# Layer 1's context sums in 16-bit halves, with paired 64-row projection terms, in a two-layer gated cross-attention kernel

**Trace summary.** The page is one execution under the profiler, slowest core; times in us unless marked ns, Lnnn a source line. Parts: engine busy times, 40 slices in busy tenths (PEclk is TensorE's granted clock), DMA queues, the critical chain, the costliest instruction groups (busy, mean ns, idle before and its releaser), DMA issues.

```text
span 133.9 us, 3914 instructions; the slowest of 8 cores (130.2 to 133.9 us)
## 1 busy us (share of the span) xinstructions
PE 120.5 (90%) x1485; PEld 90.7 (68%) x1485; DVE 95.6 (71%) x217; ACT 87.1 (65%) x185; POOL 90.9 (68%) x139
## 2 busy tenths in 40 slices
PE   6937998999998999799997999998999999999960
PEld 2213566877786779687986888886866866768750
DVE  0064879985788666389876989889966978596830
ACT  3045696597555879475277767568588988498820
POOL 8745558258998799887372760966065389789592
PEclk9995599999999999999999999999999999999998
DMA  3988999408500066200430036100000000001111
GB/s 83 170 238 275 278 295 317 147 2 206 149 2 5 2 175 191 104 5 0 130 110 0 0 89 206 60 7 0 0 0 0 7 2 0 5 0 39 34 32 42
DMA packets 6398, 11.41 MB, mean 85 GB/s; under 512 B 992, under 2 KB 2424, under 8 KB 6380
## 3 DMA queue, kind: packets, MB, share of 16 engines
q1 hardware_dynamic: 6380, 11.16, 29.1%
HBM read 10.70 MB, written 0.46 MB: 83 GB/s over the span
## 4 chain that ended last, share of the span: by engine, by line
PE 59%; DVE 9%; POOL 8%; ACT 8%; DMA 6%; issue 6%; SPq 2%; POOLq 1%; ACTq 0%; DVEq 0%
PE path_ps L382 23%; PE quad L382 20%; DMA ctf<-in_ctx_T 6%; PE quad L636 4%; PE quad L444 4%; DVE mx L1217 4%; POOL ln_rs L1493 2%; PE quad L617 2%; PE path_ps L465 2%; POOL p_lo L1504 2%; POOL ln_sh L1496 1%; ACT xn L875 1%; PE quad L512 1%; PE quad L641 1%; DVE ln_st L1189 1%
## 5 line engine op out<-in xcount | busy, mean ns | idle before, releaser
L1575 POOL TENSOR_TENSOR xres<-xres,lin 112x256 f32<-112x256 f32 x32 | 27.0, 845 | 8.5 <-ACT lin L971 7.0
L971 ACT ACTIVATE lin<-quad,cgS 112x256 f32<-112x256 f32 x32 | 13.4, 473 | 5.8 <-PE quad L382 5.7
L1504 POOL TENSOR_TENSOR p_lo<-pT,p_hi 125x896 f16<-125x896 f32 (+1 forms) x8 | 11.6, 1461 | 4.2 <-ACT p_hi L903 4.2
L875 ACT ACTIVATE xn<-xres,ln_sh,ln_rs 112x255 f32<-112x255 f32 (+1 forms) x16 | 9.6, 598 | 6.2 <-POOL ln_sh L1496 6.0
L382 PE MATMUL quad<-wexs_hi,xT_hi 128*112 128x512 f16 x32 | 12.4, 387 | 0.0
L382 PE MATMUL quad<-wexs_hi,xT_lo 128*112 128x512 f16 x32 | 12.1, 379 | 0.0
L382 PE MATMUL quad<-wexs_lo,xT_hi 128*112 128x512 f16 x32 | 12.1, 379 | 0.0
L1299 DVE TENSOR_REDUCE mx<-quad 112x8 f32<-112x896 f32 x8 | 8.6, 1087 | 3.4 <-PE quad L617 3.3
L1493 POOL TENSOR_TENSOR ln_rs<-ln_ve,cst 112x1 f32<-112x1 f32 x16 | 9.3, 579 | 2.4
L1307 DVE TENSOR_TENSOR p_lo<-pT,p_hi 112x896 f16<-112x896 f32 x8 | 9.9, 1245 | 1.3 <-ACT p_hi L960 1.3
L1490 POOL TENSOR_SCALAR ln_ve<-ln_mv 112x1 f32<-112x1 f32 x16 | 4.7, 291 | 8.7 <-DVE ln_mv L1192 7.9
(11 more groups left out here) (210 smaller groups left out, 448.6 us busy)
## 6 DMA issues: line engine op xcount, KB each, us to landing
wex<-in_w_exp SPq DMA_DIRECT2D x4, 512.0 KB, 6.2
keys<-in_ctx_n SPq DMA_DIRECT2D x4, 375.0 KB
lin<-in_w_lin SPq DMA_DIRECT2D x5, 256.0 KB, 6.1
last_ex<-in_last_rows SPq DMA_DIRECT2D x4, 256.0 KB, 7.5
ctf<-in_ctx_T SPq DMA_DIRECT2D x2, 375.0 KB, 7.1
wex<-in_ctx_T SPq DMA_DIRECT2D x2, 375.0 KB, 7.6
last<-in_last_rows SPq DMA_DIRECT2D x1, 516.0 KB, 8.0
wqk<-in_w_qk SPq DMA_DIRECT2D x1, 512.0 KB, 8.8
```

The lines of the kernel that those rows point to most:

```text
L875: act.activation(xn[b][:, 0:w], xres[:, b, 0:w], ACT.Identity, bias=ln_sh[b][:], scale=ln_rs[b][:])\
L971: act.activation(part[:, e, :], shared("EFHI"[j], b)[0:LQ, 0, n * D:(n + 1) * D], ACT.Identity, scale=cgS[b][:, e:e + 1]).then_inc(weighed ...
L1504: pool.tensor_tensor(p0(p_lo, b)[:, :, cs, :, 0:LQ].rearrange("p r c j q -> p r (c j) q"), p0T(b)[:, :, cs].rearrange("p r c (j q) -> p r ...
L1575: pool.tensor_tensor(xres[:, b], xres[:, b], part[:, e, :], ALU.add).then_inc(added.sem(b), 1)
```

**Starting point.**

| what | value |
|---|---|
| measured time | median 134.01 us (133.9 to 134.71, 3 runs) |
| profiled execution | 135.72 us, span of its slowest core 133.9 us |
| PE matmul busy | 120.5 us (90%) |
| DVE busy | 95.6 us (71%) |
| ACT busy | 87.1 us (65%) |
| POOL busy | 90.9 us (68%) |
| chain that ended last | PE 59%, DVE 9%, POOL 8%, ACT 8%, DMA 6%, issue 6% |
| DVE subtraction of f32 SBUF tiles to f16, 112x896 | 1245 ns each |
| ACT copy of f32 SBUF tiles to f16, 112x896 | 954 ns each |
| ACT copy, 128x224 | 348 ns each |

**Task.**

```python
x = x + tanh(g_xattn[0]) * cross_attention_4_heads(layernorm(x), ctx)          # layer 0
x = x + tanh(g_ffn[0])   * (layernorm(x) @ (W + lora).T + b)
# layer 1: one head, no scale
q = layernorm(x) @ Wq + bq;  k = ctx @ Wk + bk;  v = ctx @ Wv + bv
x = x + tanh(g_xattn[1]) * softmax(q @ k.T) @ v
x = x + tanh(g_ffn[1])   * (self_attention_16_heads(layernorm(x)) + top2_of_8_experts(layernorm(x)))
# x: (32, 112, 256) f32; ctx: (32, 375, 192) f32; all results in f32
```

**Patch.** The context rows, the exponentials, the sums and the projection weight are each split in two halves, so `sums1` becomes 18 f16 matmuls per element where 6 f32 ones stood, and `out1` 6 where 2 stood. ACT gets a high-half pass over each context (`ctxn_hi`), the weight (`wv1_split`) and the exponentials (`p1_hi`); DVE gets the low halves of these and of the sums. The exponentials are scaled by 16 and the sums by 1/16. In `project_k` and `project_v` the last term (low weights on the last 64 features) is contracted over 64 rows instead of 128, on the lower rows for one output and on the upper rows for the next. The order of all engines' instructions, of the loads, and of the PSUM turns is changed as well.

```diff
+        p1 = [[t[0:LKP, n * NKC * LQ:(n + 1) * NKC * LQ].rearrange("p (c q) -> p c q", c=NKC) for n in range(2)] for t in keys]
+        ctn2 = [[t[0:LKP, n * NKC * DN:(n + 1) * NKC * DN].rearrange("p (c d) -> p c d", c=NKC) for n in range(2)] for t in early]
+        wv1_hi, wv1_lo = pair("wv1s", [P, KD, D + 1])
...
+            def low_term(half, cs, ks, w, b):
+                r = slice(half * HD0, (half + 1) * HD0)
+                return lin_lo[r, w, 1, cs], (kvA[b][r, 2, ks], kvs[r, b, ks])[half]
...
                     for m in range(KD):
-                        end = mm(o[:, m, 0:LK], *terms[m][n], start=(n == 0), stop=(n == 4))
+                        w, x = terms[m][n] if n < 4 else low_term(m, slice(m * P, (m + 1) * P), slice(0, LK), WK, b)
+                        end = mm(o[:, m, 0:LK], w, x, start=(n == 0), stop=(n == 4))
...
+                terms(0)
+                terms(2)
+                last(0, 0)
+                last(2, 1)
+                terms(1)
+                last(1, 0).then_inc(vps.sem(b), 1)
...
             def sums1(b):
-                pe.wait_ge(*path.after("t1.exp", b))
-                pe.wait_ge(*cn_in.after("c", b))
+                pe.wait_ge(*path.after("p1.lo", b))
+                pe.wait_ge(*cn_s.after("lo", b))
+                (ch, cl), (ph, pl) = ctn2[b], p1[b]
                 for m in range(KD):
-                    end = group(bank(b)[:, m * LQ:(m + 1) * LQ],
-                                [(ctn[b][:, c, m * P:(m + 1) * P], p1T[b][:, c, :]) for c in range(NKC)])
+                    ms = slice(m * P, (m + 1) * P)
+                    end = group(bank(b)[:, m * LQ:(m + 1) * LQ], [t for c in range(NKC) for t in three(
+                        ch[:, c, ms], cl[:, c, ms], ph[:, c, :], pl[:, c, :])])
...
             def out1(b):
-                pe.wait_ge(*gated_wv.after("done"))
-                pe.wait_ge(*path.after("z.copy", b))
-                group(bank(b)[0:LQ, 0:D + 1], [(z[b][:, c, :], wv1[:, c, :]) for c in range(KD)]).then_inc(path.sem(b), 1)
+                pe.wait_ge(*wv1_s.after("lo"))
+                pe.wait_ge(*path.after("z.lo", b))
+                h, l = z[b]
+                group(bank(b)[0:LQ, 0:D + 1], [t for c in range(KD) for t in three(
+                    h[:, c, :], l[:, c, :], wv1_hi[:, c, :], wv1_lo[:, c, :])]).then_inc(path.sem(b), 1)
...
+            def ctxn_hi(b):
+                act.wait_ge(*cn_in.after("c", b))
+                act.wait_ge(*pv0.after("ps", b))
+                act.activation(ctn2[b][0], ctn[b], ACT.Copy).then_inc(cn_s.sem(b), 1)
...
+            def p1_hi(b):
+                act.wait_ge(*cn_s.after("lo", b))
+                hi(path, "t1.exp", b, p1[b][0], p1T[b][:], 1.0)
...
+            def ctxn_lo(b):
+                dve.wait_ge(*cn_s.after("hi", b))
+                dve.tensor_tensor(ctn2[b][1], ctn[b], ctn2[b][0], ALU.subtract).then_inc(cn_s.sem(b), 1)
...
+            def p1_lo(b):
+                dve.wait_ge(*path.after("p1.hi", b))
+                tt(p1[b][1], p1T[b][:], p1[b][0], ALU.subtract).then_inc(path.sem(b), 1)
...
+            def z_lo(b):
+                lo(path, "z.hi", b, z[b][1][:], cols(bank(b), KD, LQ), 1 / 16, z[b][0][:])
```

More of the change, by code:

```diff
@@ L222, in flamingo_kernel @@
         wf_s, wqk_s, wvg_s = (chain(n + "_s", "less_last hi lo") for n in ("wf", "wqk", "wvg"))
+        wv1_s, cn_s = chain("wv1_s", "hi lo"), chains("cn_s", "hi lo")
         wex_s = [chain(f"wex{j}_s", "less_last hi lo") for j in range(NG)]
@@ L451, in project_v, with terms, last @@
                 take("v", b)
[L452 to L455, removed]
+                def terms(c):
+                    o = shared("v", b)[0:LKP, c // 2, c % 2 * D:(c % 2 + 1) * D]
+                    for n, (x, w) in enumerate(kv_terms(WV, slice(0, D), slice(c * LKP, (c + 1) * LKP), b, False)[0:4]):
+                        mm(o, x, w, start=(n == 0), stop=False)
+                def last(c, half):
+                    w, x = low_term(half, slice(0, D), slice(c * LKP, (c + 1) * LKP), WV, b)
+                    return mm(shared("v", b)[0:LKP, c // 2, c % 2 * D:(c % 2 + 1) * D], x, w, start=False, stop=True)
+                terms(0)
[4 more added lines that the diff above has]
+                last(1, 0).then_inc(vps.sem(b), 1)
             def rows_T(n, b):
@@ L685, in _ @@
             scores0_T(1, 0)
[L686 removed]
             max0_T(1)
[L688 removed]
             project_k(2)
             scores0_T(0, 1)
[L691 to L698 removed]
+            project_q(2)
+            scores0_T(1, 1)
+            rows_T(0, 3)
+            values0(0)
+            scores0(0, 2)
+            project_k(3)
+            scores0(1, 2)
+            out0_T(0)
+            values0(1)
+            project_v(2)
+            max0_T(2)
+            out0_T(1)
+            project_q(3)
             project_o(0)
[L700 to L701 removed]
             scores0(1, 3)
[L703 removed]
             scores0_T(0, 2)
[L705 removed]
             project_o(1)
             scores0_T(1, 2)
+            scores0(0, 3)
+            layer1_A()
+            max0_T(3)
             rows_T(1, 0)
[L709 to L710 removed]
+            scores0_T(1, 3)
+            rows_T(1, 1)
             ffn0(0)
[L712 removed]
             scores0_T(0, 3)
+            values0(2)
             ffn0(1)
[L715 to L716 removed]
+            project_v(3)
+            out0_T(2)
             rows_T(2, 0)
[L718 to L719 removed]
             project_o(2)
[L721 removed]
             query_keys(0)
[L723 removed]
             values0(3)
             scores1(0)
[L726 removed]
+            rows_T(2, 1)
             out0_T(3)
             max1_T(0)
+            query_keys(1)
+            scores1_T(0)
             rows_T(1, 2)
+            scores1(1)
+            project_o(3)
+            ffn0(2)
             max1_T(1)
[L731 to L732 removed]
             sums1(0)
[L734 removed]
+            scores1_T(1)
             out1(0)
[L736 removed]
             rows_T(1, 3)
@@ L740, in _ @@
             rows_T(2, 2)
+            out1(1)
             rows_T(3, 0)
-            out1(1)
             query_keys(2)
+            project_qk(0)
             project_vg(0)
-            project_qk(0)
+            rows_T(2, 3)
             scores1(2)
-            rows_T(2, 3)
             experts(0, 0)
-            scores2(1, 0)
             max1_T(2)
             query_keys(3)
+            scores1_T(2)
+            scores2(1, 0)
             rows_T(3, 1)
-            scores1_T(2)
             experts(1, 0)
+            scores1(3)
             sums1(2)
+            max1_T(3)
             scores2(0, 0)
-            project_vg(1)
[L758 to L769, removed]
+            scores1_T(3)
+            project_qk(1)
+            max2_T(0)
+            out1(2)
+            scores2_T(1, 0)
+            scores2(1, 1)
+            sums1(3)
+            experts(2, 0)
+            scores2(0, 1)
+            rows_T(3, 2)
+            project_vg(1)
             out1(3)
@@ L1007, in _ @@
             exp0(0, 1)
+            q_hi(2)
+            probs0_hi(0, 1)
             exp0(1, 1)
             probs0_hi(1, 1)
-            probs0_hi(0, 1)
             keys_hi(3)
+            wf_hi()
             out0_hi(0)
+            xT_hi(0, 3)
+            values_hi(2)
             q_hi(3)
-            values_hi(2)
+            out0_hi(1)
             max0_copy(2)
-            out0_hi(1)
-            wf_hi()
+            wqk_split()
             exp0(0, 2)
+            exp0(1, 2)
+            probs0_hi(0, 2)
             normalise(1, 0)
-            probs0_hi(0, 2)
-            exp0(1, 2)
+            probs0_hi(1, 2)
+            normalise(1, 1)
             max0_copy(3)
-            probs0_hi(1, 2)
             xT_hi(1, 0)
-            normalise(1, 1)
+            A_split()
+            exp0(1, 3)
+            ctxn_hi(1)
             xT_hi(1, 1)
-            A_split()
+            probs0_hi(1, 3)
             exp0(0, 3)
+            ctxn_hi(0)
             probs0_hi(0, 3)
             normalise(2, 0)
-            exp0(1, 3)
+            out0_hi(2)
             xT_hi(2, 0)
-            out0_hi(2)
-            probs0_hi(1, 3)
+            values_hi(3)
+            wv1_split()
+            qk1_hi(0)
             normalise(2, 1)
-            values_hi(3)
+            wex_split(0)
             xT_hi(2, 1)
-            wex_split(0)
-            qk1_hi(0)
+            wex_split(1)
+            max1_copy(0)
+            out0_hi(3)
             qk1_hi(1)
             normalise(1, 2)
-            out0_hi(3)
-            max1_copy(0)
+            exp1(0)
+            p1_hi(0)
             xT_hi(1, 2)
-            exp1(0)
+            max1_copy(1)
             wvg_split()
-            max1_copy(1)
-            sums1_copy(0)
+            z_hi(0)
+            exp1(1)
+            p1_hi(1)
             normalise(1, 3)
-            exp1(1)
             xT_hi(1, 3)
-            wqk_split()
+            ctxn_hi(2)
+            z_hi(1)
             normalise(2, 2)
             normalise(3, 0)
```

(176 more changed lines are left out.)

164 lines of the change are left out of this document (85 added, 79 removed), and 8 rows, old and new, of the table TURNS.

**Forecast.** TensorE was taken as nearly always busy in layer 1, with DVE close behind. Savings of 0.84 us per element, 3.4 for four, were expected to arrive by half: 134.0 less 1.7 gives 132.3 us, range 130.2 to 135.0.

**Outcome.** Change in run time: +3.4%.

| | before | after |
|---|---|---|
| measured time, median of 4 runs each on the same chip | 134.19 us (133.9 to 134.71) | 138.88 us (138.59 to 139.08) |
| ratio | | 1.0343, 95% interval 1.0303 to 1.0384 |
| spans of the eight cores | 130.2 to 133.9 us | 134.6 to 137.3 us |
| PE, DVE, ACT, POOL busy on the slowest core | 120.5, 95.6, 87.1, 90.9 us | 120.0, 98.6, 92.2, 97.1 us |

The account below looks back on a forecast made before the run.

Parts of the forecast that it names:

- half of 3.4 us saved on TensorE: All four elements: TensorE saves 0.84 us each, 3.4 in all; half arrives, the rest becomes waits for DVE.
- The paired terms: Projections: 64-row terms running side by side remove one 375-column matmul (0.17 us) and one 256-column (0.11), 0.28 per element.
- The halves on TensorE: Layer 1, per element: f16 context sums hold TensorE 1.08 us for 1.37, saving 0.29; projection 0.66 for 0.93, saving 0.27.
- DVE: the sum: Added DVE passes, about 8 us: four contexts near 1.0, four exponentials near 0.5, four sums near 0.38, weight near 0.7.
- The feared way to the other side: DVE limits 55 to 95 us, half its 8 us becoming TensorE waits: 135.6 us; slower by over 1% given 0.23.

**Why the prediction was wrong.**

The prediction was 132.3 us, from half of 3.4 us saved on TensorE; the kernel takes 138.9 us, 3.4% more than before.

**The main cause is the new order, which the prediction did not price.** It costed the 16-bit halves of layer 1's context sums and the pairs of 64-row terms in layer 0's projections, and put the changed order of all engines at nothing, without a reason. With the new order alone, no halves and no pairs, the kernel is 2.64% slower (2.1% to 3.2%). With pairs alone in the old order it is 1.28% slower. With order and pairs and no halves it is 3.93% slower, and with the halves as well 3.43%. In microseconds that is about +3.5 for the order, +1.7 for the pairs and -0.7 for the halves. That 1.0264 x 1.0128 gives 1.0395, so near to 1.0393, is in part luck: the kernel before itself took 133.85 us beside the one run and 135.36 beside the other. The traces agree on the order and rank the pairs lower. From the first exponential of layer 0 to the end the median core takes 108.1 us before and 111.7 with the order alone (+3.6), and the first exponential itself starts some 0.8 us later with it (23.98 against 23.18); the pairs add 0.4 in the old order and 0.8 in the new one (112.5), and the halves take 0.5 off (112.0). In every measure the order is the largest term.

**What the order costs.** TensorE (PE) has the same work, 120.3 us with the order alone and 120.5 before, so the cost is waiting, and it is spread over the span. With the order alone PE waits 1.29 us for the copy of the score maxima on ScalarE (ACT), 0.68 for the low half of an attention output, 0.68 past 100 us for ACT's weighing of an expert, and 0.57 and 0.48 for ACT's exponentials; none of these is among the waits of the kernel before. The longest is explained. From 45 to 50 us PE is busy 3.71 of 5 us on all eight cores, against 4.67 to 4.74 before. A pass of VectorE (DVE) over two SBUF tiles was placed behind a reduction, and a one-column layer-norm step on GpSimd (POOL), 0.27 us as a rule, lasted 1.57 us until that pass had ended (1.47 or 1.48 with the order alone); ACT's normalise waited for POOL, ACT's copy of the maxima stood behind normalise, and PE waited 1.29 us for the copy. Exchanging two neighbouring DVE instructions in the changed kernel brought the step back to 0.27, PE's busy time in the stretch to 4.64 on seven cores, and the time to 138.13 us: 0.75 us less, and 1.1 us less from the first exponential on. For some two thirds of the order's cost the trace shows the waits but no run shows what makes them. Two kernels that kept the old order up to 45 or 28 us did not settle it: they took 145.1 and 141.7 us, with new collisions of their own where the orders meet.

The late milestones must not be read as the loss. The first element's third layer norm starts 4.0 us late with the order alone (53.29 us), but the first element's output projection, which starts at 39.0 in place of 35.8 us (medians of the cores), now stands behind three jobs that followed it before: the second element's weighted values, its output transposes and the third element's maxima. From 20 to 45 us PE was about as busy as before (23.1 and 23.5 of 25 us).

The Trainium skill, "SBUF — State Buffer", section "Who interferes with whom", says that a DVE instruction with two SBUF inputs contends with a GpSimd (POOL) instruction that reads SBUF. The trace agrees: the 0.27 us step took 1.57, and was 0.27 again when a DVE pass with one SBUF input came in the other's place. The same section of the Trainium skill says that issue order decides which of the two waits out the other. By the recorded starts this case differs: the POOL step began at 44.91 us, 0.75 us ahead of the DVE pass, and was the one that waited.

**The paired terms: the step had the wrong sign.** The prediction counted 0.28 us saved per element, for matmuls that run side by side. They do, but each change between 128-row and 64-row matmuls costs about 0.1 us: a 256-column matmul is followed after 0.20 or 0.25 us in place of 0.11. The values' projection of an element takes 2.07 us in place of 1.64, because its third, unpaired term pays for the changes and saves nothing. The keys' projection comes out about even (0.58 or 0.68 us for its end, by what follows, in place of 0.63). Net, some 0.4 us of PE per element is lost, an estimate of 1.6 us for four; measured with nothing else changed, the pairs cost 1.28%, of which the traces from the first exponential on show 0.4 us, and unpairing the values alone in the changed kernel gave 138.3 us (1.0281 in place of 1.0343).

The Trainium skill, "TensorEngine Tiling (Array Packing)", section "Key Properties", says that a change of the tiling mode drains TensorE. The rows agree, with 0.20 and 0.25 us around the 64-row matmuls.

**The halves on TensorE: the sign was right and the size too small.** The prediction had 0.29 us for the context sums and 0.27 for the projection. Measured are 0.48 (0.89 in place of 1.37; the f16 matmuls of 112 columns follow each other after 0.05 us and not 0.06) and 0.25, so 2.9 us for four elements. Only 0.25 us (by the times) to 0.7 us (by the ratios) of them arrives, less than the half that was expected, and the intervals overlap. The rest is most likely taken up by waits for the added steps, of which one is plain in the trace: PE waits 0.90 us for the sums' low half at the first projection, and that short pass stands in DVE's list behind 1.22 us and 0.68 us of weight halves. Without the halves the layer norms and exponentials on ACT started 0.4 to 2.0 us earlier between 54 and 85 us; by 101 us the two kernels were level.

**DVE: the sum was right, the limit was elsewhere.** The passes take 8.0 us, as forecast. The feared way to the other side, DVE as the limit between 55 and 95 us, is not what made the kernel slower: with none of these passes, but the new order and the pairs, it took 139.13 us. DVE is closer to full there, 35.0 us of 40 in place of 33.9, and waits like that of 0.90 us take back part of the saving; how much in all is not shown. What a pass costs depends on what POOL does beside it. The context's low half took 0.95 us in the changed order, but 2.56 us on average when put into the old order by hand, and that kernel took 149.7 us.

**What to carry to other kernels.**

When a diff also changes the order of a tuned kernel, price the order as a change of its own: compare TensorE's waits in both traces (a late milestone may be only work moved), and run the new order without the new work. A DVE pass over two SBUF tiles belongs where POOL has no short step on the critical chain and no row of long SBUF instructions. A 64-row matmul saves only if the time of the matmul it removes exceeds the two changes around it, so a single one is left at 128 rows.

**What the runs showed of the hardware.**

- A POOL instruction appears to be held by a DVE pass that has not begun in the records. POOL's shift started at 44.91 us and would have ended at 45.18; the DVE pass that it waited out has its start at 45.66, and DVE was still on a reduction that reads PSUM. With another DVE pass in that place the step took 0.27.
- It goes the other way too, and is then worse: a DVE pass of 0.95 us took 4.33 us while POOL ran three SBUF instructions of 1.28, 1.26 and 1.87 us back to back. It did not get in between them.
- After a stretch in which TensorE was busy 2.31 of 5 us, its granted clock was 0.52 in the next 5 us, near the lower of its two levels (1.2 GHz of 2.4). In the kernel before and in the change it is 1.00 from 20 to 125 us, so this adds to the slow hand-made orders alone.
- A change from 128-row to 64-row matmuls took 0.20 us from start to start, and the change back 0.25, where 256 columns alone take 0.11.
